# Vision transformer with 32 experts: seven low-ranked experts computed in three joint units, seven weight slots, rows requested by ScalarE

**Profile.** How to read it: one execution, slowest core, us unless ns; L and a number is a source line. 1 busy time by engine, 2 the same in 40 slices (tenths; PEclk the granted TensorE clock), 3 DMA queues, 4 the chain that set the end, 5 groups by cost and what they waited for, 6 DMA issues and landing times.

```text
span 531.2 us, 11376 instructions
## 1 busy us (share of the span) xinstructions
PE 481.9 (91%) x3913; PEld 417.3 (79%) x3914; DVE 218.2 (41%) x727; ACT 231.2 (44%) x555; POOL 140.2 (26%) x260
## 2 busy tenths in 40 slices
PE   2998987999999998789999999999999999999930
PEld 2987985778787776676677999888899999999920
DVE  5433634787887888720211212112122222222217
ACT  3743624666666654122222333333444444444414
POOL 0000101366676676800201311222221111111110
PEclk9999998999999999879999999999999999999975
DMA  7832793000000000179434666567878999899238
GB/s 246 294 120 85 270 382 120 2 12 22 32 32 22 22 31 26 60 210 280 151 109 150 186 204 201 172 224 207 265 219 251 285 289 272 259 257 309 94 102 275
DMA packets 66474, 89.64 MB, mean 169 GB/s; under 512 B 21750, under 2 KB 35936, under 8 KB 66422
## 3 DMA queue, kind: packets, MB, share of 16 engines
q1 hardware_dynamic: 62278, 80.68, 50.7%
q0 software_dynamic: 3792, 7.42, 4.1%
q10 hardware_dynamic: 352, 0.88, 0.6%
HBM read 70.41 MB, written 18.55 MB: 167 GB/s over the span
## 4 chain that ended last, share of the span: by engine, by line
PE 70%; DVE 4%; DMA 3%; issue 3%; POOL 2%; ACT 0%; POOLq 0%; DVEq 0%; SPq 0%; ACTq 0%
PE PS L1173 28%; PE PS L1163 14%; PE PS L1182 4%; PE PS L789 4%; PE PS L1192 3%; PE PS L964 3%; PE PS L1152 2%; PE PS L980 2%; PE PS L792 2%; PE PS L919 2%; PE PS L933 2%; PE PS L900 2%; DMA results<-arena 1%; DMA W<-results 1%; DMA slots<-row,slu 1%
## 5 line engine op out<-in xcount | busy, mean ns | idle before, releaser
L1173 PE MATMUL PS<-arena,W 128*128 128x128 f32 (+12 forms) x1024 | 163.6, 308 | 0.0
L1173 PEld LDWEIGHTS PS<-arena,W 128*128 128x128 f32 x1024 | 140.1, 191 | 17.3 <-issue 9.6
L772 ACT ACTIVATE arena<-PS,b12s 128x128 f32<-128x128 f32 (+12 forms) x128 | 50.9, 398 | 149.2 <-PE PS L1173 149.2
L589 POOL DMA_INDIRECT results<-arena x48 | 45.8, 954 | 239.5 <-DVE arena L1654 135.8
L1163 PE MATMUL PS<-arena,W 96*128 96x128 f32 (+12 forms) x512 | 77.4, 304 | 0.5 <-DVE arena L1639 0.5
L1163 PEld LDWEIGHTS PS<-arena,W 96*128 96x128 f32 x512 | 69.6, 191 | 5.1 <-issue 0.7
L767 ACT ACTIVATE arena<-PS,b12s 128x128 f32<-128x128 f32 (+12 forms) x128 | 50.9, 398 | 26.5 <-PE PS L1163 19.1
L1645 DVE COPY arena<-PS 64x128 f32<-64x128 f32 (+12 forms) x32 | 10.6, 330 | 112.6 <-PE PS L1182 112.6
L835 PE MATMUL PS<-tokwT,arena 128*128 128x192 f32 x256 | 44.3, 327 | 0.9 <-issue 0.5
L835 PEld LDWEIGHTS PS<-tokwT,arena 128*128 128x128 f32 x256 | 41.2, 190 | 1.4 <-issue 0.8
L1654 DVE COPY arena<-PS 128x192 f32<-128x192 f32 (+1 forms) x32 | 14.1, 439 | 67.1 <-PE PS L1192 67.1
(11 more groups left out here) (259 smaller groups left out, 690.5 us busy)
## 6 DMA issues: line engine op xcount, KB each, us to landing
W<-in_L_ffn_W_dram SPq DMA_DIRECT2D x32, 1024.0 KB, 7.8
W<-in_L_ffn_W_dram SPq DMA_DIRECT2D x32, 384.0 KB, 4.1
slots<-pad SPq DMA_DIRECT2D x1, 9312.0 KB, 29.7
arena<-in_x_dram SPq DMA_DIRECT2D x16, 512.0 KB, 4.3
W<-in_L_ffn_W_dram SPq DMA_DIRECT2D x32, 128.0 KB
W<-results SPq DMA_DIRECT2D x3, 768.0 KB, 6.1
arena<-slots SPq DMA_DIRECT2D x10, 194.0 KB, 2.5
arena<-slots SPq DMA_DIRECT2D x19, 97.0 KB, 4.7
```

The source lines that it names most:

```text
L589: pool.indirect_dma_start(out=results, out_offset=bass.IndirectOffsetOnAxis(ap=xs[k % 4][0:rows, c, D:D + 1].bitcast(u32), axis=0), in_=yb ...
L772: act.activation(h2b[:, m, 0:W], PS[:, L2_BANKS[m], 0:W], ACT.Gelu, bias=b12s[:, 4 + m, k:k + 1]).then_inc(sem("g2"), 1)
L1173: ins = pe.matmul(PS[:, L2_BANKS[m], 0:W], W2[slot][:, q, m * P:(m + 1) * P], h1b[:, q, 0:W], start=(q == 0), stop=(q == 3))
```

**Starting point.**

| quantity | before |
|---|---|
| median of 3 executions | 533.56 us (532.93 to 537.29) |
| the profiled execution's own time | 533.0 us |
| its span in the trace | 531.2 us |
| mean granted TensorE clock | 0.969 |
| busy TensorE matmul / weight load | 481.9 us / 417.3 us |
| busy VectorE / ScalarE / GpSimd | 218.2 / 231.2 / 140.2 us |
| DMA | 89.64 MB, mean 169 GB/s |
| chain that ended last | TensorE 70%, VectorE 4%, DMA 3% |

**Task.**

```python
def attention(x):                     # after a layer norm over 192; 12 heads of 16, rotary q and k
    ...                               # softmax over the 65 tokens and one sink column per head
h = patches(x) @ tok_w.T + tok_b      # x (32, 1, 256, 256); 64 patches of 32*32 an image -> (32, 64, 192)
h = concat([cls_tok, h], axis=1)      # (32, 65, 192)
h = h + attention(layernorm(h))
xt = layernorm(h).reshape(-1, 192)
scores = softmax(xt @ gate_w.T)       # 32 experts
topk_w, topk_idx = top_k(scores, 2)
topk_w = topk_w / (topk_w.sum(-1, keepdims=True) + 1e-20)
a = gelu(xt @ W1[e] + b1[e])          # for every expert e: 192 -> 512, exact gelu
a = gelu(a @ W2[e] + b2[e])           # 512 -> 512
z = a @ W3[e] + b3[e]                 # 512 -> 64, no gelu
o = z @ Wl[e] + bl[e]                 # 64 -> 192
h = h + sum over the two chosen experts of topk_w * o
```

**Change tried.** The widths of the last seven ranks become 64 (ranks 25 to 28) and 32 (ranks 29 to 31). These seven are computed in three joint units: ranks 29, 30, 31 beside rank 3, ranks 25, 26 beside rank 7, and ranks 27, 28 beside rank 11; the other 25 ranks remain single. In a joint unit layers 1 and 2 take the tokens as the stationary operand (64 or 32 columns) and 512 weight columns as the moving one; each member writes its own rows of one bank. VectorE adds the biases, which come by DMA repeated over the rows, ScalarE applies gelu in place, and TensorE transposes the 512 features back to partitions (four transposes a layer). Fifteen links of a semaphore `joint` carry a unit through the work of two single ranks. The weight ring has seven slots; the three new ones lie over buffers of the earlier stages. Each member takes a slot of its own. From rank 4 on the rows of a single rank are requested by ScalarE in its own queue, two ranks ahead, after its third gelu of layer 2. The waits for W3 and WL join that for W2. Some semaphores of the stages around are merged.

```diff
-WIDTHS = (344, 328, 304, 256, 216, 216, 192, 184, 176, 168, 160, 144, 136) + (P,) * 19
+WIDTHS = (344, 328, 304, 256, 216, 216, 192, 184, 176, 168, 160, 144, 136) + (P,) * 12 + (64,) * 4 + (32,) * 3
...
-RING = 4
+RING = 7
+SPARE_SLOT = 3
+SINGLES = 25
+JOINT = (((29, 0, 32), (30, 32, 32), (31, 64, 32)), ((25, 0, 64), (26, 64, 64)), ((27, 0, 64), (28, 64, 64)))
+JOINT_AT = (3, 7, 11)
+UNITS = []
+for _k in range(SINGLES):
+    UNITS.append((_k,))
+    if _k in JOINT_AT:
+        UNITS.append(tuple(m[0] for m in JOINT[JOINT_AT.index(_k)]))
+ORDER = [k for u in UNITS for k in u]
+TURN = {k: i for i, k in enumerate(ORDER)}
+UNIT = {k: i for i, u in enumerate(UNITS) for k in u}
+JOINED = [m[0] for g in JOINT for m in g]
+LINKS = 15
...
         tokw = scratch[0:HALF, :].rearrange("p (c n) -> p c n", c=2)
+        early = sb("early", [P, 3840])
+        tokwT = early[:, 0:GROUPS * D].rearrange("p (g n) -> p g n", g=GROUPS)
...
+        region = sb("region", [P, 9424])
...
-        W1 = [sb(f"W1_{i}", [HALF, 2, HID]) for i in range(RING)]
-        W2 = [sb(f"W2_{i}", [P, 4, HID]) for i in range(RING)]
-
-        blocks = [W2[RING - 1][:, 2 * i:2 * i + 2, :].rearrange("p a (j n) -> p (a j) n", j=4) for i in range(2)]
-        W3 = [sb(f"W3_{i}", [P, 4, BOT]) for i in range(RING)]
-        WL = [sb(f"WL_{i}", [P, D]) for i in range(RING)]
+        W1 = [sb(f"W1_{i}", [HALF, 2, HID]) for i in range(4)]
+        W2 = [sb(f"W2_{i}", [P, 4, HID]) for i in range(4)]
+
+        blocks = [W2[SPARE_SLOT][:, 2 * i:2 * i + 2, :].rearrange("p a (j n) -> p (a j) n", j=4) for i in range(2)]
+        W3 = [sb(f"W3_{i}", [P, 4, BOT]) for i in range(4)]
+        WL = [sb(f"WL_{i}", [P, D]) for i in range(4)]
+        SLOT = 6 * HID + 4 * BOT + D
+        for area in [early] + [region[:, i * SLOT:(i + 1) * SLOT] for i in range(RING - 5)]:
+            W1.append(area[0:HALF, 0:2 * HID].rearrange("p (c n) -> p c n", c=2))
+            W2.append(area[:, 2 * HID:6 * HID].rearrange("p (c n) -> p c n", c=4))
+            W3.append(area[:, 6 * HID:6 * HID + 4 * BOT].rearrange("p (c n) -> p c n", c=4))
+            WL.append(area[:, 6 * HID + 4 * BOT:SLOT])
+
+        joint_area = region[:, 2 * SLOT:2 * SLOT + 4 * HID + P]
+        b1p, b2p = joint_area[:, 0:HID], joint_area[:, HID:2 * HID]
+        hj = joint_area[:, 2 * HID:3 * HID]
+        hjT = joint_area[:, 3 * HID:4 * HID].rearrange("p (c n) -> p c n", c=4)
+        zj = joint_area[:, 4 * HID:4 * HID + P]
+        xj = row
...
+        def weights(i):
+            return 80 * (i // RING + 1) - (16 if i % RING < 3 else 0)
+        def joint_rows(g):
+            return JOINT[g][-1][1] + JOINT[g][-1][2]
+        def link(g, n):
+            return LINKS * g + n
...
+            def load_joined(g):
+                need(sp, "joint_sent", 16 * sum(len(JOINT[i]) for i in range(g - 1)))
+                if g:
+                    sp.wait_ge(sem("l4"), TURN[JOINT[g - 1][-1][0]] + 1)
+                for m, (k, at, rows) in enumerate(JOINT[g]):
+                    one = bass.ds(sp.value_load(expert_i[0:1, k:k + 1], min_val=0, max_val=EXPERTS - 1), 1)
+                    sp.dma_start(xj[g % 2][m][0:rows, :], slots[bass.ds(place_in_slots(k), rows), :]).then_inc(sem("joint_in"), 16)
+                    sp.dma_start(b1p[at:at + rows, :], b1[one, :].broadcast_to([rows, HID])).then_inc(sem("joint_in"), 16)
+                    sp.dma_start(b2p[at:at + rows, :], b2[one, :].broadcast_to([rows, HID])).then_inc(sem("joint_in"), 16)
+            def load_rows(k):
+                chunks = len(parts(k))
+                base = place_in_slots(k)
+                sp.dma_start(xs[k % 4][:, 0:chunks, :], slots[bass.ds(base, chunks * P), :].rearrange("(c p) d -> p c d", p=P)).then_inc(sem(f"xs_in{k % 4}"), 16)
+            def load_expert(i):
+                k = ORDER[i]
+                slot = i % RING
                 e = sp.value_load(expert_i[0:1, k:k + 1], min_val=0, max_val=EXPERTS - 1)
-                base = sp.value_load(base_i[0:1, k:k + 1], min_val=0, max_val=(EXPERTS - 1) * CAP)
-                slot, n = k % RING, len(parts(k))
-                if k >= RING:
-                    sp.wait_ge(sem("l4"), k - RING + 1)
-                load_first(slot, e, sem(f"w1_in{slot}"))
-                if k == 0:
-                    for i in range(NT - 4, NT):
-                        scattered(sp, i, i)
-                if k >= 4:
-                    load_rest(slot, e, sem(f"w2_in{slot}"), sem(f"w3_in{slot}"))
-                    sp.wait_ge(sem(f"sent{k % 4}"), sent(k - 4))
-                sp.dma_start(xs[k % 4][:, 0:n, :], slots[bass.ds(base, n * P), :].rearrange("(c p) d -> p c d", p=P)).then_inc(sem(f"xs_in{k % 4}"), 16)
-                if k < 4:
-                    load_rest(slot, e, sem(f"w2_in{slot}"), sem(f"w3_in{slot}"))
+                if i >= RING:
+                    sp.wait_ge(sem("l4"), i - RING + 1)
+                load_first(slot, e, sem(f"w1_in{i}" if i < 3 else f"w_in{slot}"))
+                if i == 0:
+                    for n in range(NT - 4, NT):
+                        scattered(sp, n, n)
+                if i < 4:
+                    load_rows(k)
+                load_rest(slot, e, sem(f"w_in{slot}"))
+                for g in range(len(JOINT)):
+                    if i + 1 == TURN[JOINT[g][0][0]]:
+                        load_joined(g)
...
+            for u, members in enumerate(UNITS):
+                pool.wait_ge(sem("y_out"), u + 1)
+                if u:
+                    all_gone(u - 1)
+                if len(members) == 1:
+                    k = members[0]
+                    for c, rows in parts(k):
+                        send(yb[u % 3][0:rows, c, :], xs[k % 4][0:rows, c, D:D + 1], sem(f"sent{k % 4}"))
+                else:
+                    for m, k in enumerate(members):
+                        if m:
+                            pool.wait_ge(sem("joint_sent"), joint_sent(members[m - 1]))
+                        rows = WIDTHS[k]
+                        send(yb[u % 3][0:rows, m, :], xj[joint_of(members) % 2][m][0:rows, D:D + 1], sem("joint_sent"))
...
+            def joint_gelu(g, n):
+                act.wait_ge(sem("joint"), link(g, n - 1))
+                rows = joint_rows(g)
+                act.activation(hj[0:rows, :], hj[0:rows, :], ACT.Gelu).then_inc(sem("joint"), 1)
+            for k in range(SINGLES):
                 W = WIDTHS[k]
+                g = joint_at(k)
                 for m in range(4):
                     act.wait_ge(sem("l1"), 4 * k + m + 1)
                     act.activation(h1b[:, m, 0:W], PS[:, L1_BANKS[m], 0:W], ACT.Gelu, bias=b12s[:, m, k:k + 1]).then_inc(sem("g1"), 1)
...
                     if m == 0 and k:
                         act.wait_ge(sem("l3"), k)
                     act.activation(h2b[:, m, 0:W], PS[:, L2_BANKS[m], 0:W], ACT.Gelu, bias=b12s[:, 4 + m, k:k + 1]).then_inc(sem("g2"), 1)
+                    if m == 1 and g is not None:
+                        joint_gelu(g, 5)
+                    n = k + 2
+                    if m == 1 and 4 <= n < SINGLES:
+                        base = act.value_load(base_i[0:1, n:n + 1], min_val=0, max_val=(EXPERTS - 1) * CAP)
+                    if m == 2 and 4 <= n < SINGLES:
+                        chunks = len(parts(n))
+                        act.wait_ge(sem(f"sent{n % 4}"), sent(n - 4))
+                        act.dma_start(xs[n % 4][:, 0:chunks, :], slots[bass.ds(base, chunks * P), :].rearrange("(c p) d -> p c d", p=P)).then_inc(sem(f"xs_in{n % 4}"), 16)
+                if g is not None:
+                    joint_gelu(g, 10)
...
+            def joint_turn_rows(g, k):
+                pe.wait_ge(sem("g1"), 4 * k + 2)
+                pe.wait_ge(sem("joint_in"), joint_in(g))
+                for m, (pos, at, rows) in enumerate(JOINT[g]):
+                    for q in range(2):
+                        ins = pe.transpose(PS[0:HALF, 2, q * P + at:q * P + at + rows], xj[g % 2][m][0:rows, q * HALF:(q + 1) * HALF],
+                                           ident[0:rows, 0:rows])
+                ins.then_inc(sem("joint"), 1)
+            def joint_layer1(g):
+                for pos, at, rows in JOINT[g]:
+                    i = TURN[pos]
+                    pe.wait_ge(sem(f"w_in{i % RING}"), weights(i))
+                pe.wait_ge(sem("joint"), link(g, 2))
+                for q in range(2):
+                    for pos, at, rows in JOINT[g]:
+                        ins = pe.matmul(PS[at:at + rows, 1, :], xjT[:, q, at:at + rows], W1[TURN[pos] % RING][:, q, :],
+                                        start=(q == 0), stop=(q == 1), skip_group_check=True)
+                ins.then_inc(sem("joint"), 1)
+            def joint_turn(g, bank, n):
+                pe.wait_ge(sem("joint"), link(g, n - 1))
+                rows = joint_rows(g)
+                for c in range(4):
```

(223 more changed lines are left out.)

65 lines of the change are left out of this document (28 added, 37 removed).

**Forecast.** TensorE was taken to bound the late expert stage: seven single experts, 46.8 us, become three joint units, 32.5 us, saving 14.3 us, less 1.3 us charged for adds and gelus. Predicted 520.5 us, range 511 to 531.

**Outcome.** Slower: a run takes 2.9% more time than it did.

The change made the kernel slower: 552.98 us (median of 4, 545.13 to 554.01) against 533.24 us, ratio 1.029 (95% interval 1.024 to 1.034). The forecast was 520.5 us, 511 to 531. The profiled execution took 554.0 us, its span is 552.2 us, its mean granted clock 0.931 (0.969 before). It is the one slow execution of the four, so the ratio is that of the other three (545.13, 552.81 and 553.16 us), while the medians alone would give 1.037.

A forecast was written before the change was run, and what follows sets the result against it.

The forecast's parts named there:

- close behind: Late expert stage: TensorE busy 30.00 of 30 us, DMA share 0.98; a width-128 expert costs TensorE's period, 6.69 us.
- the members of a joint unit overlap on TensorE: Layers 1 and 2 of joint units: members overlap almost fully, about 0.05 us more for the second.
- Layers 1 and 2: Joint units: twelve instruction slots of 0.50 us (pair) or 0.55 us (three), giving 6.0 and 6.5 us.
- transposes and layers 3 and 4: Joint units: these add some 4.3 us for a pair and 5.4 us for three.
- adds and gelus of 512 columns: Joint units: mostly hidden between pieces of a single expert's work of 1.5 us or more; 1.3 us charged.
- 14.3 were forecast: Expert stage: us saved by three joint units at 32.5 us in place of seven single experts at 46.8 us.
- Row requests from ACT go out about one period before use, which should do: Single ranks' row requests: a lead of about one period was taken as enough; no cost was charged.
- The ring of seven slots: Weight loads: early 30 us windows have 15 us of free DMA time, so weights run ahead and TensorE stays the bound.
- The rival named: Joint units: without overlap three units cost 52 us, with 1.5 us waits each, near 543 us; slower overall given 0.08.

**Why the prediction was wrong.**

The cause of the slowdown is this. ScalarE, whose gelus TensorE needs at every step, was given a DMA request that must wait until the scatter of four ranks back has landed, and ScalarE works through its instructions in order. The scatters form a chain of their own, each started when the one before has landed, 6 to 8 us later, and the joint units add four links to it. TensorE stood still for 13.7 and 15.4 us until such a chain ended. With nothing changed but that VectorE copies the destination numbers and ScalarE waits for that copy instead of for the scatter, the kernel took 524.4 us instead of 553.0 (by the ratios to the kernel before 0.978 / 1.029 = 0.95, or 27 us).

Point by point:

- That TensorE bounds the late stage, with DMA close behind, was right for the kernel before: 30.00 of 30 us at a DMA share of 0.98. The forecast then treated "close behind" as enough. What counts for scatters and row requests is how long one takes to land, not whether the bytes fit: a scatter landed after 2.3 us on quiet DMA engines at the end (share 0.07), and after a median of 6.5 us over the stage of the kernel after.
- That the members of a joint unit overlap on TensorE was right, and the price was set too high. Layers 1 and 2 were put at 6.0 us for two members and 6.5 for three, 18.5 us for the three units, and transposes and layers 3 and 4 at 14.0 us more, 32.5 in all. The chain of waits of the kernel after shows layer 1 and layer 2 of the unit of three:

```profile
292.71 1.85 PE PS L1344 x12
...
299.00 3.56 PE PS L1362 x24
```

  That is 5.4 us. Layer 2 of a pair took 3.58 us with 16 instructions, so the third member was free: 24 instructions of 512 columns in eight slots of 0.445 us. The Trainium skill, page "TensorE: Matmul & The Clock Gate", section "Why this matters for your kernels", states that outputs at separate groups of 32 PSUM partitions let small matmuls run at the same time, and gives 2.38 times for three; the trace agrees that they do, and with eight slots for 24 instructions gives an estimated factor of three here: an instruction of 344 columns took 0.30 us in the kernel before, which makes 0.45 us for 512 columns alone. All work of the three units on TensorE took 10.9 (layer 2) + 6.1 (layer 1) + 3.6 and 1.6 (transposes) + 2.8 (layer 3) + 2.6 (layer 4) = 27.5 us in the kernel after, 19.3 us less than seven single ranks of 6.69 us, where 14.3 were forecast. Layers 1 and 2 are 17.0 us of it (18.5 forecast), the rest 10.5 (14.0 forecast), so most of the excess stood in the transposes and the small layers.
- That adds and gelus of 512 columns are hidden was right: the list of waits has no wait of TensorE over 1 us for them.
- "Row requests from ACT go out about one period before use, which should do" (ACT is ScalarE) is the step that failed, and twice. First, it looked at the request's distance to its use and not at what the request itself waits for, nor at what stands behind it on ScalarE. Second, one period was too short even without joint units: with 32 single ranks, and of the change only the requests by ScalarE, the new layout and the merged waits, the kernel took 545.9 us against 535.4, with a ring of four as with one of seven. With the ring of four TensorE waited 8.0 us for rows (1.0 in the kernel before): they landed 6.7 us (median) after their request, with 6.8 us to their use where it was read, against 3.4 us for SyncE's, and the scatters for which the requests wait started 7.0 us apart in the mean (400 to 470 us), slower than TensorE's 6.69. Layout and merged waits were not told apart from the requests. The page "DMA: Bandwidth & Descriptors" of the Trainium skill, section "Issuing engines are not separate DMA queues", says that requests from different engines run on the same 16 DMA engines and that issuing on several saves only the time of issuing; this fits, as rows in a queue of their own landed later, not sooner.
- The serial scatters of a joint unit were not in the sum at all. The diff shows them: each member waits for the one before. With one scatter for each unit the kernel took 534.4 us, 18.6 us less than the kernel after (some 17 by the ratios).
- The ring of seven slots was expected to let the weights run ahead without harm. Without joint units, where it could be told apart, it did neither harm nor good: 545.9 us with seven slots and with four. With joint units and loads held to five slots ahead the kernel took 560.4 us, so a shorter reach is no cure. That full DMA engines make each link of the chain longer is likely, since a scatter that took 2.3 us at a share of 0.07 took 8.2 us at 1.09 in the kernel with one scatter for each unit, but no run took the load off them.
- The rival named, that the members' matmuls don't overlap and the kernel ends near 543 us, came nearer to the 553.0 us than the forecast did, by accident; its mechanism did not occur.

The sum of the profiled execution: the expert stage grew by 19.7 us. TensorE's work there fell by 19.3 us (at the full clock), so 39 us came in: 13.7 and 15.4 us of the two holes, 4.8 us of late rows, and the rest, some 5 us by subtraction, fits the slow clock behind the holes (granted 0.73 from 353 to 365 us and 0.71 from 459 to 470 us, between the levels of 1.2 and 2.4 GHz). That was not measured by itself; the share of the clock that is missing in these 23 us, 12 x 0.27 + 11 x 0.29 = 6.4 us, is an estimate of it. With the wait taken off ScalarE the stage took 263.2 us (234.6 to 497.8), 11.6 us less than before.

**What to carry to other kernels.**

Before a DMA request moves to a compute engine's queue, list every semaphore that it waits for, follow each to the chain that raises it, and count that chain's links against the period of the bounding engine. If the chain is longer at any point, the engine stops with work in hand. Freeing the buffer by a small copy took the whole loss away here. Leaving the request with SyncE, which has no gelus to hold up, is the other way; no run tried it with joint units, where SyncE's wait would hold up the weights instead. The wait for the scatter of four ranks back stood before the change too, on SyncE, where TensorE waited 1.0 us for rows; on ScalarE, with four more links in the chain, it held TensorE for 29.1 us.

**What the runs showed of the hardware.**

- Members of a joint unit at 32 rows of PSUM each ran three at a time: 24 f32 instructions of 512 columns in 3.56 us, as long as 16 at 64 rows (3.58 us).
- In the kernel with one scatter for each joint unit, a scatter of 128 rows of 768 bytes took 2.3 us to land at the end of the stage, where the share of the DMA engines was 0.07, and 8.2 us where it was 1.09.
- In the kernel after, TensorE's granted clock was 1.00 in the 35 us before the first hole of 13.7 us, 0.71 over the window with the hole and 0.73 over the 12 us behind it, then 1.00 again.
